# Selective scans that take their kept state from a leading column

**Profile.** The page is one execution under the profiler, slowest core; times in us unless marked ns, Lnnn a source line. Parts: engine busy times, 40 slices in busy tenths (PEclk is TensorE's granted clock), DMA queues, the critical chain, the costliest instruction groups (busy, mean ns, idle before and its releaser), DMA issues. The chain is left out here.

```text
span 17272.7 us, 184002 instructions
## 1 busy us (share of the span) xinstructions
PE 13791.2 (80%) x38048; PEld 5663.2 (33%) x38048; DVE 15432.7 (89%) x20519; ACT 12036.2 (70%) x24501; POOL 12923.5 (75%) x6313
## 2 busy tenths in 40 slices
PE   7988978888888878888888886877777767777776
PEld 2222233333333333333333333533223233333333
DVE  6666579999999989999999995789999988999998
ACT  3555666667777756666777774578888857888886
POOL 0000079999999979999999993289988868999886
PEclk9999989999999989999999997988888888888888
DMA  1000033333333333333333332122222212222221
GB/s 25 17 15 15 5 92 106 108 108 107 107 107 107 106 91 106 108 107 107 108 107 107 106 106 73 49 80 83 79 81 79 79 49 77 81 81 80 78 80 47
DMA packets 543167, 1404.61 MB, mean 81 GB/s; under 512 B 135567, under 2 KB 191927, under 8 KB 539431
## 3 DMA queue, kind: packets, MB, share of 16 engines
q1 hardware_dynamic: 542034, 1392.84, 27.9%
HBM read 1311.24 MB, written 58.30 MB: 79 GB/s over the span
## 5 line engine op out<-in xcount | busy, mean ns | idle before, releaser
L1067 PE MATMUL PS<-Hc,ident 128*128 128x448 f32 x16128 | 7471.6, 596 | 1978.4 <-POOL Hc L1381 1622.4
L1373 POOL TENSOR_TENSOR Tr<-du,BC 128x1344 f32<-128x1344 f32 x2688 | 8167.7, 3039 | 33.0 <-DVE du L1252 32.8
L1067 PEld LDWEIGHTS PS<-Hc,ident 128*128 128x128 f32 x16128 | 3095.7, 204 | 6228.9 <-POOL Hc L1381 2604.0
L1189 ACT ACTIVATE PS<-dl,A 128x448 f32<-128x448 f32 x5376 | 3403.5, 633 | 2047.8 <-DVE Hr L1299 1248.0
L1381 POOL TENSOR_TENSOR Hc<-Hr,BC 128x448 f32<-128x448 f32 (+1 forms) x2688 | 3897.9, 1450 | 1008.7 <-DVE Hr L1299 923.8
L1299 DVE TENSOR_TENSOR_SCAN PS<-PS,st,Tr 128x448 f32<-128x448 f32 x3072 | 3362.7, 1138 | 135.1 <-ACT st L1203 132.9
L1306 DVE TENSOR_TENSOR Hc<-PS,BC 128x448 f32<-128x448 f32 x4480 | 2574.8, 609 | 0.0
L1197 ACT ACTIVATE PS<-cs,lneps,A 128x448 f32<-128x448 f32 x2688 | 1942.4, 723 | 173.9 <-DVE PS L1299 170.8
L1282 DVE SCALAR_TENSOR_TENSOR PS<-PS,Tr 128x448 f32<-128x448 f32 x2688 | 1657.6, 617 | 218.7 <-ACT PS L1197 208.5
L1189 ACT ACTIVATE Ar<-dl,A 128x448 f32<-128x448 f32 x2688 | 1768.6, 658 | 0.0
L1299 DVE TENSOR_TENSOR_SCAN Hr<-PS,st,Tr 128x448 f32<-128x448 f32 x1536 | 1754.6, 1142 | 0.0
(11 more groups left out here) (268 smaller groups left out, 16156.8 us busy)
## 6 DMA issues: line engine op xcount, KB each, us to landing
BC<-bcscratch SPq DMA_DIRECT2D x5376, 224.0 KB, 3.6
zscratch<-zst SPq DMA_DIRECT2D x84, 224.0 KB, 1.9
bcscratch<-rows SPq DMA_DIRECT2D x336, 56.0 KB, 2.9
z<-zscratch SPq DMA_DIRECT2D x28, 672.0 KB, 4.7
xg<-mid SPq DMA_DIRECT2D x12, 1176.0 KB, 7.9
xr<-mid SPq DMA_DIRECT2D x56, 168.0 KB, 2.8
rl<-rows SPq DMA_DIRECT2D x56, 168.0 KB, 3.3
Q<-part SPq DMA_DIRECT2D x72, 98.0 KB, 4.3
```

The lines of the kernel that those rows point to most:

```text
L1067: e.matmul(PS[:, YB + c, 0:T], K["ident"][:], Hc[:, g % NHC, c, :], start=False, stop=(nn == 15)).then_inc(y_done, 1)
L1189: e.activation(decay_at(u), dl[:, q % 2, c, :], ACT.Exp, scale=A[:, q // NT, c, nn:nn + 1]).then_inc(a_done, 1)
L1373: e.tensor_tensor(Tr[:, g % NTR], du[:, q % 2], b, ALU.mult).then_inc(t_done, 1)
```

**Starting point.**

- time, median of 3 runs (us): 17281.12 (17278.57 to 17281.14)
- span of the profiled execution (us): 17272.7
- VectorE (DVE) busy (us): 15432.7 (89%)
- TensorE (PE) busy (us): 13791.2 (80%)
- GpSimd (POOL) busy (us): 12923.5 (75%)
- ScalarE (ACT) busy (us): 12036.2 (70%)
- scans of layer 1, first and last start (us): 2328.3, 10437.6
- scans of layer 3, first and last start (us): 11320.6, 16978.0

**Task.**

```python
# layer 1: 8 scan orders, 192 channels, 16 states per channel
def step(hc, inp):
    u_t, d_t, B_t, C_t = inp
    hc = hc * jnp.exp(d_t[..., None] * A[None]) + (d_t * u_t)[..., None] * B_t[:, :, None, :]
    return (hc, jnp.einsum('bkdn,bkn->bkd', hc, C_t))
...
# layer 3: 4 scan orders, the same sizes, written with cumulative sums
dA = dlt[..., None] * A_log[None, :, :, None, :]
phi = jnp.exp(-jnp.cumsum(dA, axis=3))
dbx = dlt[..., None] * jnp.swapaxes(b, 2, 3)[:, :, None] * xs[..., None]
h = phi * jnp.cumsum(dbx / (phi + 1e-12), axis=3)
y = jnp.einsum('bkdln,bknl->bkdl', h, c) + Ds[None, :, :, None]
```

**Patch.** Every scan gets 449 columns in place of 448. Its first column yields the kept state, and the start operand is now always a constant. In layer 1 the decay of that column is 0 and its input is the kept state; in layer 3 its decay is the kept state, its start is 1.0 and its input is 0. ScalarE writes the three leading columns of a group with one small copy (`seed`), one group ahead of its scans; in the first pass of a scan order it copies zeros (`still`). VectorE sets the constant zero columns once per pair. Layer 3 has six decay buffers in place of four.

```diff
-    NA, NW = (4, 3) if ratio else (2, 0)
+    NA, NW = (6, 3) if ratio else (2, 0)
+    TW = T + 1
...
-            Ar = sb("Ar", [128, NA, T])
+            Ar = sb("Ar", [128, NA, TW])
...
-        Tr = sb("Tr", [128, NTR, 3, T])
-        Hr = sb("Hr", [128, NH, 3 - ON_DVE, T])
+        Tr = sb("Tr", [128, NTR, 3, T if ratio else TW])
+        Hr = sb("Hr", [128, NH, 3 - ON_DVE, TW])
...
-        def decay_at(u):
-            return Ar[:, u % NA, :] if ratio else PS[:, u % NA, 0:T]
-
-        def state_at(g, c):
-            return PS[:, HB + c, 0:T] if c < ON_DVE else Hr[:, g % NH, c - ON_DVE, :]
+        def decay_at(u, first):
+            return Ar[:, u % NA, first:TW] if ratio else PS[:, u % NA, first:TW]
+
+        def input_at(g, c):
+            return PS[:, (3 * g + c) % NW, 0:TW] if ratio else Tr[:, g % NTR, c, :]
+
+        def state_at(g, c, first):
+            return PS[:, HB + c, first:TW] if c < ON_DVE else Hr[:, g % NH, c - ON_DVE, first:TW]
+
+        def seed_at(g):
+            return Ar[:, 3 * g % NA:3 * g % NA + 3, 0] if ratio else Tr[:, g % NTR, :, 0]
...
+            def seed(g):
+
+                q, nn = divmod(g, 16)
+                ring = NA // 3 if ratio else NTR
+                if g >= ring:
+                    e.wait_ge(s_done, 3 * (g - ring + 1))
+                if q % NT:
+                    e.wait_ge(st_done, 2 * (g - 15))
+                else:
+                    e.wait_ge(zeroed, 1)
+                e.activation(seed_at(g), st[:, nn, :] if q % NT else still[:], ACT.Copy).then_inc(seeded, 1)
...
+                if c == 0 and g + 1 < NG:
+                    seed(g + 1)
...
                 e.wait_ge(a_done, u + 1)
+                e.wait_ge(seeded, g + 1)
...
-                e.tensor_tensor_scan(state_at(g, c), decay_at(u), PS[:, u % NW, 0:T] if ratio else Tr[:, g % NTR, c, :],
-                                     0.0 if q % NT == 0 else st[:, nn, c:c + 1], ALU.mult, ALU.add).then_inc(s_done, 1)
+                e.tensor_tensor_scan(state_at(g, c, 0), decay_at(u, 0), input_at(g, c), 1.0 if ratio else 0.0,
+                                     ALU.mult, ALU.add).then_inc(s_done, 1)
...
+            if not ratio:
+                e.memset(PS[:, 0:NA, 0:1], 0.0).then_inc(zeroed, 1)
...
-                e.tensor_tensor(Tr[:, g % NTR], du[:, q % 2], b, ALU.mult).then_inc(t_done, 1)
+                e.tensor_tensor(Tr[:, g % NTR] if ratio else Tr[:, g % NTR, :, 1:TW], du[:, q % 2], b,
+                                ALU.mult).then_inc(t_done, 1)
...
-                e.tensor_tensor(Hc[:, g % NHC, ON_DVE:3], Hr[:, g % NH], c_, ALU.mult).then_inc(hp_done, 1)
+                e.tensor_tensor(Hc[:, g % NHC, ON_DVE:3], Hr[:, g % NH, :, 1:TW], c_, ALU.mult).then_inc(hp_done, 1)
```

More of the change, by code:

```diff
@@ L987, in scans @@
         BC = sb("BC", [128, NBS, 2, T])
-        Tr = sb("Tr", [128, NTR, 3, T])
-        Hr = sb("Hr", [128, NH, 3 - ON_DVE, T])
+        Tr = sb("Tr", [128, NTR, 3, T if ratio else TW])
+        Hr = sb("Hr", [128, NH, 3 - ON_DVE, TW])
         Hc = sb("Hc", [128, NHC, 3, T])
-        st = sb("st", [128, 16, 3])
+        st, still = sb("st", [128, 16, 3]), sb("still", [128, 3])
         sems = Sems(chip, ctx)
         c_ld, set_up, a_exp, y_init = sems("c_ld"), sems("set_up"), sems("a_exp"), sems("y_init")
+        zeroed, seeded = sems("zeroed"), sems("seeded")
         xp_ld = [sems("xp_ld") for _ in range(2)]
@@ L1188, in decay @@
                     e.wait_ge(s_done, u - NA + 1)
-                e.activation(decay_at(u), dl[:, q % 2, c, :], ACT.Exp, scale=A[:, q // NT, c, nn:nn + 1]).then_inc(a_done, 1)
+                e.activation(decay_at(u, 1), dl[:, q % 2, c, :], ACT.Exp, scale=A[:, q // NT, c, nn:nn + 1]).then_inc(a_done, 1)
             def weight(u):
@@ L1196, in weight @@
                     e.wait_ge(s_done, u - NW + 1)
-                e.activation(PS[:, u % NW, 0:T], cs[:, q % 2, c, :], ACT.Tanh, scale=A2[:, q // NT, c, nn:nn + 1],
+                if u == 0:
+                    e.wait_ge(zeroed, 1)
+                e.activation(PS[:, u % NW, 1:TW], cs[:, q % 2, c, :], ACT.Tanh, scale=A2[:, q // NT, c, nn:nn + 1],
                              bias=K["lneps"][:]).then_inc(w_done, 1)
@@ L1202, in keep_psum @@
                 e.wait_ge(h_done, ON_DVE * (g + 1))
-                e.activation(st[:, nn, 0:ON_DVE], PS[:, HB:HB + ON_DVE, T - 1], ACT.Copy).then_inc(st_done, 1)
+                e.activation(st[:, nn, 0:ON_DVE], PS[:, HB:HB + ON_DVE, T], ACT.Copy).then_inc(st_done, 1)
             def keep_sbuf(g):
@@ L1207, in keep_sbuf @@
                 e.wait_ge(s_done, 3 * g + 3)
-                e.activation(st[:, nn, ON_DVE:3], Hr[:, g % NH, :, T - 1], ACT.Copy).then_inc(st_done, 1)
+                e.activation(st[:, nn, ON_DVE:3], Hr[:, g % NH, :, T], ACT.Copy).then_inc(st_done, 1)
+            def seed(g):
[6 more added lines that the diff above has]
+                else:
+                    e.wait_ge(zeroed, 1)
+                e.activation(seed_at(g), st[:, nn, :] if q % NT else still[:], ACT.Copy).then_inc(seeded, 1)
             if not ratio:
@@ L1222, in act @@
             made = 0
+            seed(0)
             for u in range(-2, NU):
@@ L1280, in input2 @@
                 e.wait_ge(t_done, g + 1)
-                p = PS[:, u % NW, 0:T]
+                p = PS[:, u % NW, 1:TW]
                 e.scalar_tensor_tensor(out=p, in0=p, scalar=1.0, in1=Tr[:, g % NTR, c, :], op0=ALU.add,
@@ L1305, in project @@
                     e.wait_ge(y_done, 3 * (g - NHC) + c + 1)
-                e.tensor_tensor(Hc[:, g % NHC, c, :], state_at(g, c), BC[:, g % NBS, 1, :], ALU.mult).then_inc(h_done, 1)
+                e.tensor_tensor(Hc[:, g % NHC, c, :], state_at(g, c, 1), BC[:, g % NBS, 1, :], ALU.mult).then_inc(h_done, 1)
             e.wait_ge(c_ld, 48)
@@ L1315, in dve @@
             e.reduce_sum(dsum[:], ds[:], axis=AX.X)
+            e.memset(still[:], 0.0)
+            if not ratio:
+                e.memset(PS[:, 0:NA, 0:1], 0.0).then_inc(zeroed, 1)
             for s in range(48):
                 prepare(0, s)
+            if ratio:
+                e.wait_ge(x_free, use(0, "total", 2) + 1)
+                e.wait_ge(cs_ready, 3)
+                e.memset(PS[:, 0:NW, 0:1], 0.0).then_inc(zeroed, 1)
+            e.wait_ge(zeroed, 1)
             if not ratio:
```

**Estimate beforehand.** The prediction took VectorE to set the pace, with GpSimd close behind. From a ceiling of some 410 us it expected 240 us in layer 1 plus 96 in layer 3, 336 us saved, hence 16,945 us, range 16,860 to 17,090.

**Effect.** Change in run time: -1.8%.

The changed kernel takes 16,965.7 us, median of 4 runs (16,959.26 to 16,973.15), against 17,279.85 us for the kernel before in the runs on the same chip. The ratio is 0.982, with a 95% interval from 0.9806 to 0.9834: 314 us less.

The account below looks back on a forecast made before the run.

Parts of the forecast that it names:

- 62 ns for each scan off: VectorE's scans in layers 1 and 3: a constant start in place of the pointer saves 62 and 63 ns each, 431 us.
- The column that it added at 2.4 ns: VectorE, each of 8064 scans: one column more costs about 2.4 ns, 19 us in all.
- time on the path to the end: Both scan layers: the saving shows in the pace, constant against pointer passes 67.1 against 70.2 us, 90.6 against 93.1.
- GpSimd, busy 64 of 67 us, would leave little beyond the pace: Layer 1: GpSimd, busy 64.2 of 67 us in a constant pass, allows little gain beyond 2.5 us per pointer pass.
- The slower way that it named: GpSimd's products take 8% longer, layer 1 passes about 72.4 us, the kernel about 17,530 us; chance of slower 0.07.
- the copies into the leading columns on ScalarE's slack in layer 1: ScalarE: 2688 seeds at 193 ns, 520 us, fit slack in layer 1 and take part of layer 3's saving back.
- layer 1 was put at 240 us: Layer 1: 2.5 us saved in each of 96 pointer passes, 240 us.
- layer 3 was put at 96 us: Layer 3: 2.0 us saved in each of 48 pointer passes, 96 us.
- The 69 and 90 us: Layers 1 and 3: lengths given for a pointer pass, with VectorE busy 67.3 of 69 and 85.6 of 90 us.
- Some 410 us could have been saved: Ceiling for both scan layers: 431 us from the removed pointer, against 19 us for the added columns.

**Why the prediction was right, and where its terms were off.**

The main cause of the measured outcome is the operand through which six of every seven scans took their start: a pointer to a column that holds the kept state. It makes VectorE's scan of 448 columns take 1135 to 1148 instead of 1073 to 1084 ns, and VectorE sets the pace of both scan layers. Shown from both sides: with only that operand replaced by a constant in the kernel before (kept states not carried on), the time fell to 0.9788 of before (0.9773 to 0.9803), and with only that operand put back into the changed kernel it rose to 1.005 of before (1.0035 to 1.0065).

- The prediction took 62 ns for each scan off, from the constant-start scans that the kernel before already had in the first pass of each scan order. That held: 1135 became 1075 ns. The column that it added at 2.4 ns costs no more than that: 1073 became 1075.
- It saw this as time on the path to the end. That held too: VectorE lost 392.5 us of work and the span 306.4.
- It reckoned that GpSimd, busy 64 of 67 us, would leave little beyond the pace of the passes that already had a constant, and so took part of layer 1's saving away. This step was not borne out. With GpSimd's products at 1028 or, with the rows of the states spaced otherwise, at 1129 ns, layer 1 took 7876 and 7882 us. Though busy 94% of layer 1 with the longer products (7438 of 7882 us), GpSimd still waited 313 us there for scans, 2.8 us in each of 112 passes. What held layer 1 back was VectorE's wait until ScalarE has kept the state in PSUM: VectorE had 265 us less to do there, that wait grew by 30 us, and 231 us were gained.
- The slower way that it named, GpSimd's work 8% longer in the new layout, had the wrong sign: the inputs stayed at 3039 ns and the products became 9 and 8% shorter.
- It put the copies into the leading columns on ScalarE's slack in layer 1 and gave part of layer 3's gain back to them. The mechanism was right: without the copies (kept states again not carried on), the stretch of scans is 12 us shorter in layer 1 and 41 us in layer 3, and VectorE's two waits for ScalarE, for a kept PSUM state in layer 1 and for a weight in layer 3, fall by 52 us together.
- The sizes: layer 1 was put at 240 us and gave 231; layer 3 was put at 96 us and gave 76. That layer 1 came so near is in part luck, as its deduction was put down to the wrong engine. The term that was mis-sized is layer 3's: 1.6 us for each of 48 passes in place of 2.0. Together 307 us in the profiled span, where 336 were forecast, and 16,965.7 us where 16,945 were. The 69 and 90 us for which it gave the engines' busy times as passes are stretches a little shorter than a pass (70.2 and 93.1 us); nothing in its sum hangs on that.

Some 410 us could have been saved by the lengths of the scans, and not all that is missing is accounted for. In the kernel before with only the constant start, the two layers were 250 + 98 = 348 us shorter, while VectorE's busy time fell by 399; of the 51 us between, 29 are in the same two waits for ScalarE (154 to 173 us for the kept states, 208 to 218 us for the weights). The rest was not traced to a single wait.

**What to carry to other kernels.**

On an engine that sets the pace, compare the forms of one instruction in the trace: if some passes already run it with a constant where others point to an operand, the difference times the count is the prize. The length of such passes bounds what reaches the end: here they were 3.1 us shorter in layer 1 and 2.5 in layer 3, and 2.4 and 1.6 us came for each pass. A busy share of 94% on the second engine did not make it a limit; look at what it waits for. Moving work to another engine cost little in layer 1, 12 us for 1792 copies, and more in layer 3, where VectorE already waits for that engine's weights: 41 us for 896 copies, or 46 ns of the 193 that one takes.

**What the hardware showed that was not expected.**

A start operand of one column has its own price in VectorE's scans. It was 62 to 64 ns for each scan in the kernel before, where it held changing states (1135 against 1073 ns), and 68 to 69 ns with the pointer put back into the changed kernel, where it was a fixed tile of zeros or ones (1143 against 1075 ns). The Trainium skill says in "VectorE: DVE Perf Modes", section "Scalar operands", that such an operand is read per partition and converted on load; the runs here show what reading it costs in a scan, not which step of it takes the time.

A scan takes 1073 ns for 448 columns where VectorE's product in layer 3 of the same width takes 617, about 1 ns more per column:

```profile
L1282 DVE SCALAR_TENSOR_TENSOR PS<-PS,Tr 128x448 f32<-128x448 f32 x2688 | 1657.6, 617 | 218.7 <-ACT PS L1197 208.5 <-POOL Tr L1373 6.6
```

An extra column is cheap beside the pointer: with 449 columns the scan takes 1075 ns. The Trainium skill says in "DVE: opcode table, instruction layouts, handler registers and perf-mode slots", section "Datapath and trigger behaviour", that the built-in scan runs at half throughput; the two rows agree with that if both operations have the same fixed cost, which no run here shows.

GpSimd's product of 128x448 took 0.97 or 1.13 us by the buffer that it read. With the state rows 449 columns apart, two of three products in layer 1 took 0.97 us and the third 1.13 (mean 1028 ns); with rows 448 or 464 apart all took 1.13. There are three such buffers, used in turn, and these lines of GpSimd's timeline in the changed kernel (start us, length us, line) show the cycle:

```profile
2415.62 0.98 POOL L1416 TENSOR_TENSOR Hc<-Hr,BC 128x448 f32<-128x448 f32 x1 [2.34 <-DVE Hr L1325]
...
2419.64 0.97 POOL L1416 TENSOR_TENSOR Hc<-Hr,BC 128x448 f32<-128x448 f32 x1
...
2423.66 1.14 POOL L1416 TENSOR_TENSOR Hc<-Hr,BC 128x448 f32<-128x448 f32 x1
...
2427.76 0.97 POOL L1416 TENSOR_TENSOR Hc<-Hr,BC 128x448 f32<-128x448 f32 x1
```

Why a buffer is quick or slow was not tried. With the rows 464 apart the scan layers took at most 6 us more each, since GpSimd did not set the pace; the step from 1.13 to 0.97 us is 14% of such a product.
